# Where VectorE's masks stand in a graph attention kernel, and which engine adds the empty rows

## What was changed

Six things are moved. (1) On the queue, the first half of unit pair 0 stands right behind the first four tiles of x and ahead of the next four, and the last 16 tiles of x stand behind pair 2 instead of ahead of it. (2) The masks of units 0 to 2 and the splits are taken in another order: the first quarter mask behind `scores(0)`, where VectorE waits for ScalarE's exponential, the other quarters of unit 0 with `row_weights(0)` and `split` ahead of `deviations(1)`, units 1 and 2 in its steps. (3) Units 3, 4 and 5 are masked ahead of `deviations(2)`, and so all later ones up to unit 19 two places earlier. (4) The empty rows of all blocks are added by VectorE in `result_of`; GpSimd's loop goes. (5) The result of block 6 stands behind the last masks. (6) `den_rows` of the last group is copied by ScalarE, ahead of its copy of the sums, instead of by VectorE.

```diff
...
@@ -242,21 +236,23 @@
 
         @block.sync
         def _(sp):
-            for k in range(2):
+            def load_x(k):
                 tiles = slice(*STAGES[k])
                 sp.dma_start(x_sb[:, tiles, :], x_v[:, tiles, :]).then_inc(x_landed[k], 16)
+
             for i in range(2):
+                load_x(i)
                 half = slice(i * 4 * BLOCK, (i + 1) * 4 * BLOCK)
                 sp.dma_start(ring[:, 0, half], adj_g[0][0][:, half]).then_inc(first_landed[i], 16)
+            load_x(2)
             for pair in range(1, LAST_PAIR):
-                if pair < 3:
-                    tiles = slice(*STAGES[pair + 1])
-                    sp.dma_start(x_sb[:, tiles, :], x_v[:, tiles, :]).then_inc(x_landed[pair + 1], 16)
                 g, t0, step = UNITS[2 * pair]
                 cols = 2 * step * GROUPS[g][1] * BLOCK
                 if pair >= RING:
                     sp.wait_ge(masks_ready, 2 * (pair - RING) + 2)
                 sp.dma_start(ring[:, pair % RING, 0:cols], adj_g[g][t0 // (2 * step)]).then_inc(pair_landed[pair % RING], 16)
+                if pair == 2:
+                    load_x(3)
             sp.wait_ge(masks_ready, 2 * (LAST_PAIR - RING) + 2)
             sp.dma_start(ring[:, LAST_PAIR % RING, 0:4 * BLOCK], adj_g[2][3][:, 0:4 * BLOCK]).then_inc(next_to_last_landed, 16)
             for i in range(PER):
@@ -319,20 +315,6 @@
 
             pool.wait_ge(neg_min_ready, 1)
             nc.gpsimd.partition_all_reduce(neg_min_all[:], neg_min[:], P, RMAX).then_inc(neg_min_all_ready, 1)
-
-
-            pool.wait_ge(mean_H_ready, 1)
-            for g, (b0, width) in enumerate(GROUPS[:LAST_GROUP]):
-                pool.wait_ge(is_empty_ready, g + 1)
-                for b in range(width):
-                    pool.wait_ge(x_and_b_ready, b0 + b + 1)
-                    rows = x_sb[:, (b0 + b) * PER:(b0 + b + 1) * PER, :]
-                    empty = is_empty[:, g, 0:width * PER].rearrange("p (m b) -> p m b", b=width)[:, :, b:b + 1]
-                    nc.gpsimd.tensor_tensor(empty_rows, mean_H[:].unsqueeze(1).to_broadcast([P, PER, D]),
-                                            empty.to_broadcast([P, PER, D]), ALU.mult).then_inc(empty_rows_ready, 1)
-                    pool.wait_ge(empty_rows_ready, b0 + b + 1)
-                    nc.gpsimd.tensor_tensor(rows, rows, empty_rows, ALU.add).then_inc(empty_rows_added, 1)
-                    pool.wait_ge(empty_rows_added, b0 + b + 1)
 
         @block.scalar
         def _(act):
@@ -380,17 +362,22 @@
                     act.wait_ge(lines_in_psum, 1)
                     nc.scalar.copy(lines[:], ps_lines).then_inc(lines_ready, 1)
 
+            def copy_den(g):
+                act.wait_ge(fours_done, (FIRST[g] + COUNT[g]) // 4)
+                if g > 0:
+                    act.wait_ge(den_in_psum, g)
+                nc.scalar.copy(den_rows[:], bank[:, DEN_BANK, :]).then_inc(den_rows_ready, 1)
+
             for g, (b0, width) in enumerate(GROUPS):
+                if g == LAST_GROUP:
+                    copy_den(g)
                 for b in range(width):
                     act.wait_ge(sums_done, banks_before(g) + b + 1)
                     if g > 0:
                         act.wait_ge(products_done, b0)
                     nc.scalar.copy(sums_T[:, b, :], bank[:, b, :]).then_inc(sums_copied, 1)
                 if g < LAST_GROUP:
-                    act.wait_ge(fours_done, fours_before(g + 1))
-                    if g > 0:
-                        act.wait_ge(den_in_psum, g)
-                    nc.scalar.copy(den_rows[:], bank[:, DEN_BANK, :]).then_inc(den_rows_ready, 1)
+                    copy_den(g)
 
             for m in range(0, PER, 2):
                 row = (BLOCKS - 1) * PER + m
@@ -501,38 +488,26 @@
             def between_0(i):
                 if i < 4:
                     stats_of(4 + i)
-                elif i in (4, 6):
-                    mask_quarter(0, i // 2 - 2)
                 elif i == 5:
                     sum_of_halves(1)
-                elif i == 7:
-                    negative_mean(1).then_inc(means_ready, 1)
-                elif i == 8:
+                elif i == 6:
                     dve.wait_ge(v_rows_ready, 1)
                     nc.vector.scalar_tensor_tensor(out=product[:], in0=v_rows[:, 1, :], scalar=0.0, in1=v_rows[:, 1, :],
                                                    op0=ALU.max, op1=ALU.mult, accum_out=dst_square[:])
+                elif i == 7:
+                    negative_mean(1).then_inc(means_ready, 1)
+                elif 8 <= i < 11:
+                    dot_of(i - 8)
+
+            def between_1(i):
+                if i < 4:
+                    mask_quarter(1, i)
+                elif i == 4:
+                    split(2)
+                elif i < 9:
+                    mask_quarter(2, i - 5)
                 else:
-                    dot_of(i - 9)
-
-            def between_1(i):
-                if i == 0:
-                    mask_quarter(0, 2)
-                elif i == 1:
-                    row_weights(0)
-                elif i == 2:
-                    mask_quarter(0, 3)
-                elif i in (3, 4):
-                    mask_quarter(1, i - 3)
-                elif i == 5:
-                    split(0)
-                elif i == 6:
-                    split(1)
-                elif i in (7, 8):
-                    mask_quarter(1, i - 5)
-                elif i == 9:
-                    split(2)
-                else:
-                    stats_of(i - 2)
+                    stats_of(i - 1)
 
             def between_2(i):
                 if i < 8:
@@ -540,7 +515,7 @@
 
             def between_3(i):
                 if i < 8:
-                    mask_quarter(11 + i // 4, i % 4)
+                    mask_quarter(13 + i // 4, i % 4)
 
             def scores(k, last_dot=None):
                 tiles = slice(*STAGES[k])
@@ -571,7 +546,7 @@
                 if g > 0:
                     dve.wait_ge(results_ready, GROUPS[g][0])
                 nc.vector.tensor_scalar(is_empty[:, g, 0:count], bank[:, SMALL_BANK, 0:count], 0.0, None,
-                                        ALU.is_equal).then_inc(is_empty_ready, 1)
+                                        ALU.is_equal)
                 nc.vector.tensor_scalar(den[:, 0:count], bank[:, SMALL_BANK, 0:count], TINY, None, ALU.max).then_inc(den_read, 1)
                 dve.wait_ge(den_read, g + 1)
                 link(nc.vector.reciprocal(inv_den[:, 0:count], den[:, 0:count]))
@@ -579,14 +554,12 @@
             def result_of(g, b, done):
                 b0, width = GROUPS[g]
                 k = b0 + b
-                if g == LAST_GROUP:
-                    for m in range(PER):
-                        row = x_sb[:, k * PER + m, :]
-                        last = nc.vector.scalar_tensor_tensor(out=row, in0=mean_H[:], scalar=is_empty[:, g, m:m + 1], in1=row,
-                                                              op0=ALU.mult, op1=ALU.add)
-                    link(last)
-                else:
-                    dve.wait_ge(empty_rows_added, k + 1)
+                for m in range(PER):
+                    row = x_sb[:, k * PER + m, :]
+                    at = m * width + b
+                    last = nc.vector.scalar_tensor_tensor(out=row, in0=mean_H[:], scalar=is_empty[:, g, at:at + 1], in1=row,
+                                                          op0=ALU.mult, op1=ALU.add)
+                link(last)
                 dve.wait_ge(products_done, k + 1)
                 for m in range(PER):
                     row = x_sb[:, k * PER + m, :]
@@ -607,47 +580,56 @@
             deviations(0, between_0)
             nc.vector.tensor_scalar(minus_bound[:], dst_square[:], -HALF_NORM, -HALF_NORM, ALU.mult, ALU.add)
             scores(0, dot_of(3))
+            mask_quarter(0, 0)
+            row_weights(0)
+            mask_quarter(0, 1)
+            mask_quarter(0, 2)
+            split(0)
+            mask_quarter(0, 3)
+            split(1)
             deviations(1, between_1)
             for t in range(4, 8):
                 last = dot_of(t)
             scores(1, last)
-            for t in range(10, 16):
+            for t in range(11, 16):
                 last = stats_of(t)
             link(last)
             link(sum_of_halves(2))
             negative_mean(2).then_inc(means_ready, 1)
             row_weights(1)
-            mask_unit(2)
+            mask_unit(3)
             split(3)
-            mask_unit(3)
+            mask_unit(4)
+            mask_unit(5)
             deviations(2, between_2)
             scores(2)
-            mask_unit(4)
+            mask_unit(6)
             row_weights(2)
-            mask_unit(5)
-            for n in range(6, 8):
-                split(n - 2)
-                mask_unit(n)
-            for n in range(8, 11):
-                for t in range(*[(16, 22), (22, 28), (28, 32)][n - 8]):
+            mask_unit(7)
+            split(4)
```

(30 more changed lines are left out.)

## What the kernel has to compute

```python
N, D = 4096, 128
def layer(X, A, W_fc, b_fc, w_att, b_att):
    H = X @ W_fc + b_fc
    d = H.shape[1]
    s_src = H @ w_att[:d]
    s_dst = H @ w_att[d:]
    scores = s_src[:, None] + s_dst[None, :] + b_att
    scores = jnp.where(A > 0, scores, jnp.float32(NEG_INF))     # NEG_INF = -1e9
    alpha = jax.nn.softmax(scores, axis=1)
    return alpha @ H
h = jnp.maximum(_layernorm(x, axis=-1), 0.0)
x = x + layer(h, adj, W_fc, b_fc, w_att, b_att)
```

## Where the time went without the edit

| | |
|---|---|
| time, median of 3 runs | 188.67 us (188.51 to 188.70) |
| the profiled execution | 188.76 us, span 186.9 us, mean granted TensorE clock 0.982 |
| PE busy | 161.0 us (86%) |
| DVE busy | 143.9 us (77%) |
| ACT, POOL busy | 33.0 and 33.8 us (18% each) |
| HBM read | 69.34 MB, 382 GB/s over the span |

### Its profile

How to read it: one execution, slowest core, us unless ns; L and a number is a source line. 1 busy time by engine, 2 the same in 40 slices (tenths; PEclk the granted TensorE clock), 3 DMA queues, 4 the chain that set the end, 5 groups by cost and what they waited for, 6 DMA issues and landing times.

```text
span 186.9 us, 2502 instructions
## 1 busy us (share of the span) xinstructions
PE 161.0 (86%) x866; PEld 113.6 (61%) x866; DVE 143.9 (77%) x394; ACT 33.0 (18%) x91; POOL 33.8 (18%) x46
## 2 busy tenths in 40 slices
PE   0508968999879998989899997999999999999960
PEld 0306636867556766556568664686876866977740
DVE  1699999998999667999978769999673935685560
ACT  2344636136067100000050000000000004000010
POOL 2120104000050020000000009990000000199000
PEclk9999997999999999999999999999999999999996
DMA  6999999999999999999999999999999999995102
GB/s 142 403 444 426 438 410 433 438 407 442 429 417 435 424 424 431 424 428 429 415 421 426 431 426 427 421 400 413 435 418 423 436 435 424 410 394 221 60 4 60
DMA packets 8368, 71.61 MB, mean 383 GB/s; under 512 B 929, under 2 KB 1698, under 8 KB 3490
## 3 DMA queue, kind: packets, MB, share of 16 engines
q1 hardware_dynamic: 7776, 71.18, 91.3%
q10 hardware_dynamic: 578, 0.26, 0.5%
HBM read 69.34 MB, written 2.10 MB: 382 GB/s over the span
## 4 chain that ended last, share of the span: by engine, by line
PE 43%; DMA 28%; DVE 22%; issue 3%; ACT 1%; SPq 0%; DVEq 0%
DMA ring<-adj 28%; PE bank L791 16%; PE bank L797 15%; DVE mask L442 7%; PE bank L815 6%; DVE low L465 4%; PE bank L839 4%; DVE mask L451 2%; PE bank L829 1%; DVE weighted L676 1%; DVE low L565 1%; DVE stats L459 1%; ACT weighted L349 1%; DVE rstd L498 1%; DVE x_sb L585 1%
## 5 line engine op out<-in xcount | busy, mean ns | idle before, releaser
L442 DVE TENSOR_SCALAR mask<-ring 128x2048 fp32r<-128x2048 int32 (+1 forms) x67 | 79.5, 1205 | 19.1 <-DMA ring<-adj 10.2
L791 PE MATMUL bank<-mask,high 128*128 128x512 f32 x256 | 81.1, 419 | 14.8 <-DVE mask L442 7.5
L797 PE MATMUL bank<-mask,low 128*128 128x512 f32 x256 | 75.7, 398 | 0.0
L791 PEld LDWEIGHTS bank<-mask,high 128*128 128x128 f32 x256 | 46.8, 194 | 37.3 <-DVE mask L442 16.5
L797 PEld LDWEIGHTS bank<-mask,low 128*128 128x128 f32 x256 | 49.2, 192 | 11.1
L331 POOL TENSOR_TENSOR high_bits<-mean_H,is_empty 128x512 f32<-128x512 f32 x7 | 10.0, 1427 | 81.0 <-DVE is_empty L573 44.5
L388 ACT COPY sums_T<-bank 128x512 f32<-128x512 f32 x8 | 4.2, 597 | 111.7 <-PE bank L797 111.7
L815 PE MATMUL bank<-mask,w_cols 128*32 128x512 bf16 x256 | 19.7, 392 | 0.0
L334 POOL TENSOR_TENSOR x_sb<-x_sb,high_bits 128x512 f32<-128x512 f32 x7 | 13.6, 1936 | 0.6
L815 PEld LDWEIGHTS bank<-mask,w_cols 128*32 128x32 bf16 x256 | 5.9, 95 | 10.8 <-issue 6.4
L594 DVE SCALAR_TENSOR_TENSOR x_sb<-bank,inv_den,x_sb 128x128 f32<-128x128 f32 x32 | 9.0, 341 | 4.2 <-PE bank L839 3.0
(11 more groups left out here) (80 smaller groups left out, 61.7 us busy)
## 6 DMA issues: line engine op xcount, KB each, us to landing
ring<-adj SPq DMA_DIRECT2D x18, 2048.0 KB, 15.9
ring<-adj SPq DMA_DIRECT2D x16, 1536.0 KB, 10.9
ring<-adj SPq DMA_DIRECT2D x3, 1024.0 KB, 9.3
out<-x_sb SPq DMA_DIRECT2D x7, 256.0 KB, 13.0
x_sb<-x SPq DMA_DIRECT2D x1, 1024.0 KB, 16.4
ring<-adj SPq DMA_DIRECT2D x4, 256.0 KB, 14.7
x_sb<-x SPq DMA_DIRECT2D x2, 256.0 KB, 3.7
x_sb<-x SPq DMA_DIRECT2D x1, 512.0 KB, 10.1
```

What stands on the lines that cost most here:

```text
L442: nc.vector.tensor_scalar(mask[:, n % MASKS, 0:cols], ring[:, n // 2 % RING, n % 2 * cols:(n % 2 + 1) * cols], 0.0, None, ALU.is_gt).then_ ...
L791: nc.tensor.matmul(bank[:, b, :], high[:, t, :], mask[:, n % MASKS, cols], start=(t == 0), stop=False)
L797: last = nc.tensor.matmul(bank[:, b, :], low[:, t, :], mask[:, n % MASKS, cols], start=False, stop=(t == T - 1))
```

## Measured

The kernel needs nearly the same time, 0.3% less.

The changed kernel took 188.22 us (median of 20 runs, 187.57 to 188.81) against 188.71 us of the kernel before (median of 20 runs beside them): ratio 0.997, 95% interval 0.9958 to 0.9982. The profiled execution took 187.98 us, span 186.1 us. So it is faster, by about half a microsecond; the single runs of either kernel scatter by over one.

A forecast was written before the change was run, and what follows sets the result against it. TensorE was taken to work almost unbroken from about 93 us behind the adj stream, the end set by the last masks, TensorE's last sums and a fixed tail; -0.65 at the end and -0.25 from the stream gave 187.8 us, range 186.9 to 188.7.

The forecast's parts named there:

- Middle: While GpSimd adds empty rows, six masks take 1.82 us each, 0.95 alone; without that overlap TensorE is about 1.4 us ahead.
- End: From the mask at 164.29 us VectorE's chain of masks and results counts, done near 173.9; TensorE gains 0.65 us.
- Copy of the denominators: At the end, copying the denominators on ScalarE instead of VectorE is worth 0.
- Head: Reordered masks, splits and first loads count 0: same bytes queued, VectorE waiting for transfers again long before 93 us.
- Stream: The adj stream moved 416 GB/s beside GpSimd's empty rows, 428 in the next stretch; 0.25 us may come back.
- The rival: 8 us of empty rows on VectorE hold the last masks back about a microsecond: 189.6 us; slower given 0.11.

## Review

### Why the prediction was right, and where it missed

The forecast was 187.8 us, 0.9 under the kernel before; measured were 188.2 and a ratio of 0.997, inside the range of 186.9 to 188.7 and on the side that was forecast. The gain is about six tenths of the forecast one, and two of its terms missed. VectorE masks the matrix unit by unit as its transfers land, and TensorE works a unit off once it is masked and adds up denominators after each four units; the start of these denominators says how far TensorE has come.

**The main cause.** GpSimd's work on the empty rows made VectorE's masks slow, 1.82 us each instead of 0.90, just where TensorE waited for them. Taking it away puts TensorE 1.4 to 1.5 us ahead at unit 43 (the start of the denominators behind that unit: 119.52 us before, 118.11 with this part alone; the four units 40 to 43 took 9.26 us before and 7.76 in the changed kernel). By itself that is worth nothing: with this part alone the kernel took 188.86 against 188.67 us, ratio 1.0004 (0.9993 to 1.0015), as VectorE's three results, now 2.27 us each, held its last masks back to 175.25 us. With the result of block 6 behind the last masks, and the copy of the denominators on ScalarE, it is worth 0.7 us: 187.92 against 188.67 us, ratio 0.9966 (0.9954 to 0.9979). The change has both and a new head (all that stands ahead of unit 20) besides, and comes to 0.997 (0.9958 to 0.9982).

**Middle: mechanism right, size in part by luck.** The forecast was that the overlap with GpSimd slowed the masks and that TensorE would be 1.4 us ahead without it. It gained 1.49 between units 31 and 43. But the 1.4 goes by TensorE's idle time in that stretch, 1.46 us, and 0.58 of idle time is left there after the change. The named waits shrank by 0.80 us only; the other 0.7 lay in time that counts as busy, where the next units started 1.95 and 1.73 us apart instead of 1.49 and 1.36.

**End: the cap real, the size near by luck.** The forecast was 0.65 us, held there by VectorE's chain of masks and results behind the transfer for unit 68. TensorE's last denominators start 0.51 us earlier (176.39 against 176.90) and the last operations on empty rows 0.62 earlier (179.74 against 180.36). The forecast had the mask of unit 70 done at 172.5 us. TensorE began that unit at 173.46 us before, so by that row a mask at 172.5 would have allowed some 0.9 us (an estimate); the forecast does not say how it came to 0.65. The mask was done at 172.94, since the transfer had come 0.74 us later, and TensorE began at 173.00. The cap showed when the head was put back: 0.51 us more lead at unit 67 ended in 176.36 us against 176.39, with a wait of 0.34 us for the mask of unit 70. Moving one more result behind the last masks took that wait away and brought 175.90 us, ratio 0.9941 (0.9919 to 0.9963).

**Copy of the denominators: right.** Called worth 0; from TensorE's last denominators to its next matmuls it is 1.78 us after and 1.89 before, 0.11 us. No run had it alone.

**Head: the step that failed.** It was counted 0, since the queue carries the same bytes and VectorE waits for transfers again later. TensorE is 0.74 us late at unit 31, and with the new head alone the kernel took 189.56 against 188.67 us, ratio 1.0054 (1.0035 to 1.0073). VectorE's return to waiting for transfers proves only that VectorE is not behind; the transfer itself came later. The last of its 16 increments, for units 30 and 31, comes at 90.31 to 90.59 us in each of four kernels with the new queue order and new first masks, and at 89.36 to 89.63 in four with the old ones. That goes with an 8 KB fetch of instructions over DMA, which starts at 88.8 to 89.1 us in the first four and at 93.1 to 93.6 in the others; that the fetch is the cause is read from the traces, and no run tested it. Besides that, with two more units of the stream masked ahead of the last stage's norm and split, the weights of that stage come at 57.95 instead of 53.03 us, TensorE waits 3.05 us for tile 16, the first of that stage, and its granted clock falls, to 0.50 from 63 to 65 us. From there it works without a named wait and reaches unit 31 just as that unit's late mask is done, so that either loss alone gives the same time: with these masks put back in their place, the wait is gone, TensorE waits 1.46 us for the mask of unit 30 instead, and stands at 96.17 us where the changed kernel has 96.03. In the changed kernel the cap at the end hides most of the head's loss: 187.92 us with the old head against 188.22 (ratios 0.9966 and 0.997, intervals nearly the same).

**Stream: wrong.** Its 0.25 us, to come from fewer late masks, did not come. GB/s from 111 to 130 us rose from 416 to 421, but the transfer for unit 68 landed at 164.95 instead of 164.21 us, 0.74 later, and at 164.9 to 165.3 in each of the six kernels in which VectorE adds the empty rows (164.51 with the new head alone, where GpSimd adds them). In these six an 8 KB fetch of instructions starts at 150.0 to 153.2 us and the last increment of the transfer then under way falls 0.9 to 1.0 us behind; in the other two it starts at 168 us, when it holds up no mask. So the empty rows on VectorE have a price that the forecast left out, and it is this late transfer from which the chain at the end starts. Again this is read from the traces, with no run that moved the fetch alone. The Trainium skill, "DMA: Bandwidth & Descriptors", section "Why a DMA increments its semaphore by 16 and not by 1", says that a transfer runs on up to 16 engines which finish independently and counts as landed with the last. The traces agree: of the 16 increments for units 30 and 31, fifteen come from 87.20 to 88.79 us before and from 87.12 to 88.74 in the changed kernel, and the last at 89.57 and 90.31.

**The rival.** That empty rows on VectorE hold the last masks back by a microsecond was named as the way to slower. It is half true: with that part alone the last quarters start 0.40 us later than before (175.25 against 174.85), and the time is the same as before. The moved result of block 6 is what prevents it: with it and the old head they start at 172.83 us.

### What to carry to other kernels

When two engines work in turns, a faster middle reaches the end only through the last chain of the engine that feeds the end: walk that chain from its last transfer to its last output, and move out of it what nothing waits for. An engine that takes its work in order pays for work "ahead" if it waits for a transfer with the work of a later stage behind it. And the same bytes on a queue are not the same arrival times: a transfer has landed only with its last increment, so read that time at the unit that matters, and look at what else went over DMA just then. Where two losses end at the same time, undoing one of them shows nothing of its size.

### What the runs showed of the hardware

- A mask of 128x1536 took 0.95 us alone (0.90 from one to the next in a row) and 1.82 while GpSimd added and multiplied in SBUF, operation for operation. GpSimd's multiplication took 1.65 us there and 1.05 at 162.71 us, where VectorE made no mask.
- Behind an idle time of 3.05 us TensorE's granted clock fell from 1.00 to 0.50 (63 to 65 us) and was back at 1.00 from 67 us; four matmuls took 1.91 and 1.79 us instead of 1.09.
- With the DMA share at 1.00 fifteen of a transfer's 16 increments came within 0.1 us of each other in two kernels (88.79 and 88.74 us for the fifteenth), and the last at 89.57 and 90.31. In all eight kernels the last increment fell 0.8 to 1.0 us behind in the transfer during which an 8 KB fetch of instructions started near 89 or 93 us, and 0.9 to 1.0 us in the one near 150 or 153 us.
